# Node update: the order of DVE's factors and statistics in one step

## The diff under test

In DVE's loop over the steps, the factors of group n-2 come first in step n, then the statistics of group n. The dots stay last. No instruction is added or taken away.

```diff
                 for n in range(NG + 2):
-                    if n < NG:
-                        statistics(n)
                     if n >= 2:
                         factors(n - 2)
                     if n < NG:
+                        statistics(n)
                         dots(n)
```

## What the kernel has to compute

```python
n0 = xc * jax.lax.rsqrt(var + eps) * gamma0 + beta0        # o0, o1: linear outputs of the second graph layer
n1 = o1 * (jax.lax.rsqrt(nrm1 + eps) * gamma1)[None, :, None]
x = x + jnp.concatenate([n0, n1.reshape(n, 3 * C)], -1)
# what the fourth layer needs of it
y = (x - mean(x)) / jnp.sqrt(var(x) + eps)
weights = y @ wr + br
x = x + scatter(mlp(y[chosen]) * w_chosen) + y
```

## Where the time went without the edit

| what | us |
|---|---|
| time, median of three runs | 3351.96 |
| the profiled execution's own time | 3340.03 |
| its span | 3338.0 |
| PE busy | 2836.2 |
| DVE busy | 2348.2 |
| ACT busy | 1684.9 |
| first and last start of the residual's matmul in the stage | 2475.0, 2678.8 |

### Profiler output for the unedited kernel

One profiled execution on the slowest core, in us unless ns is written; L12 is line 12 of the kernel. 1 busy time (PEld: TensorE's weight loads), 2 busy tenths in 40 slices (PEclk: granted clock), 3 DMA queues, 4 the chain that ended last, 5 costly groups with the idle time before them and its releaser, 6 DMA issues. The chain is left out here.

```text
span 3338.0 us, 55017 instructions
## 1 busy us (share of the span) xinstructions
PE 2836.2 (85%) x19056; PEld 2533.6 (76%) x19056; DVE 2348.2 (70%) x5767; ACT 1684.9 (50%) x3514; POOL 1377.1 (41%) x1290
## 2 busy tenths in 40 slices
PE   7873897199999999999999488876988826999997
PEld 5763332199999999999999466655778826999997
DVE  6873564278888888888888477766966668555654
ACT  4652664145444544445444277756966610444443
POOL 7777267623434433443432445421101101555562
PEclk9986898599999999999999799997999958999999
DMA  8842784301121211221210223315756610111110
GB/s 249 237 101 86 188 205 126 110 23 61 53 75 59 76 58 64 67 91 50 73 34 21 71 87 104 113 37 170 245 167 203 196 70 10 37 45 45 42 46 29
DMA packets 146919, 319.29 MB, mean 96 GB/s; under 512 B 66972, under 2 KB 71694, under 8 KB 144000
## 3 DMA queue, kind: packets, MB, share of 16 engines
q1 hardware_dynamic: 80736, 150.44, 15.3%
q0 software_dynamic: 65280, 144.12, 13.5%
q10 hardware_dynamic: 624, 21.18, 1.8%
HBM read 228.61 MB, written 131.81 MB: 108 GB/s over the span
## 5 line engine op out<-in xcount | busy, mean ns | idle before, releaser
L1336 PE MATMUL bank<-moe_w_high,moe_h_high 128*128 128x256 f32 x1600 | 464.9, 291 | 14.2 <-DVE moe_h_low L1302 12.1
L1337 PE MATMUL bank<-moe_w_low,moe_h_high 128*128 128x256 f32 x1600 | 452.8, 283 | 0.0
L1338 PE MATMUL bank<-moe_w_high,moe_h_low 128*128 128x256 f32 x1600 | 452.7, 283 | 0.0
L1118 POOL DMA_INDIRECT scratch_X<-moe_rows,moe_tab x200 | 220.4, 1102 | 561.8 <-DVE moe_rows L1265 513.0
L1187 ACT ACTIVATE moe_h_raw<-bank,moe_b 128x320 f32<-128x320 f32 x640 | 335.0, 528 | 222.7 <-PE bank L1338 217.8
L1336 PE MATMUL bank<-moe_x_high,moe_w_high 128*128 128x320 f32 x1280 | 396.9, 310 | 2.4 <-DVE moe_x_low L1288 2.4
L1337 PE MATMUL bank<-moe_x_low,moe_w_high 128*128 128x320 f32 x1280 | 396.6, 310 | 0.0
L1338 PE MATMUL bank<-moe_x_high,moe_w_low 128*128 128x320 f32 x1280 | 396.5, 310 | 0.0
L1108 POOL DMA_INDIRECT moe_rows<-scratch_X,moe_tab x200 | 253.7, 1269 | 219.0 <-DMA moe_tab<-scratch_moe_table 157.3
L1336 PEld LDWEIGHTS bank<-moe_w_high,moe_h_high 128*128 128x128 f32 x1600 | 306.6, 192 | 20.2 <-DVE moe_h_low L1302 16.4
L1337 PEld LDWEIGHTS bank<-moe_w_low,moe_h_high 128*128 128x128 f32 x1600 | 307.1, 192 | 0.0
(11 more groups left out here) (388 smaller groups left out, 7805.1 us busy)
## 6 DMA issues: line engine op xcount, KB each, us to landing
rt_rows<-scratch_X SPq DMA_DIRECT2D x40, 512.0 KB, 7.2
scratch_D<-moe_zeros SPq DMA_DIRECT2D x40, 512.0 KB
ns_rows<-scratch_X SPq DMA_DIRECT2D x40, 512.0 KB
ns_dd<-scratch_D POOLq DMA_DIRECT2D x40, 512.0 KB, 4.9
nu_rows<-scratch_X SPq DMA_DIRECT2D x40, 512.0 KB, 4.2
out<-nu_base POOLq DMA_DIRECT2D x40, 512.0 KB
moe_w_raw<-in_moe_w SPq DMA_DIRECT2D x16, 1024.0 KB
rt_comp<-in_sh_row SPq DMA_DIRECT2D x80, 128.0 KB
```

The lines of the kernel that those rows point to most:

```text
L1118: pool.indirect_dma_start(out=DST, out_offset=bass.IndirectOffsetOnAxis(ap=entry(i, k, j, 0), axis=0), in_=rows[r][:, j, :], in_offset=Non ...
L1336: pe.matmul(out, a[0][sa], b[0][sb], start=start, stop=False)
L1337: pe.matmul(out, a[0][sa], b[1][sb], start=False, stop=False)
L1338: return pe.matmul(out, a[1][sa], b[0][sb], start=False, stop=stop)
```

## Timing with the edit

Run time went down by 0.93%.

The change makes the kernel faster: 3318.7 us, the median of four runs (3313.12 to 3327.92), against 3352.98 us of the kernel before in the same series. The ratio is 0.9907, with a 95% interval of 0.9882 to 0.9931, which is 23 to 40 us.

A forecast was written before the change was run, and what follows sets the result against it. The prediction took a two-group ring through TensorE, DVE and ACT to bound the stage. With TensorE the limit, 39 groups times 0.76 us (29 us) less 2 us saves 27 us: 3325 us, 8 times in 10 between 3316 and 3338.

The forecast's parts named there:

- the mechanism: Residual matmul stage: a ring over two groups, from sum through DVE and ACT to matmul, lasts 10.2 us, 5.1 a group.
- the saving in the stage: Residual matmul stage: TensorE becomes the limit at 4.37 us a group; 27 us saved, all of it kept.
- DVE's and ACT's own order: On DVE, the factors need nothing of group n-1 and stand behind its statistics only by program order.
- The size: Residual matmul stage: 39 groups times 0.76 us is 29 us, less 2 us for filling and draining: 27 us saved.
- The slack: Residual matmul stage: nt of group n+1 ready about 7.5 us after the sum of group n-2; TensorE wants it at 8.7.
- The strongest objection: Row and store transfers at 203 GB/s can't follow the 235 GB/s asked; the stage keeps its pace, 3350 us.

## Looking back

### Why the prediction was right

It forecast 3325 us, between 3316 and 3338, and the kernel took 3318.7 us against 3352.98 us before (ratio 0.9907, 0.9882 to 0.9931). The direction and the mechanism held, and the saving in the stage was sized within 1 us. By the medians it was 34 us, where 27 had been forecast.

**Main cause.** Before the change the stage was paced by a loop through three engines that spanned two groups: TensorE ended the sum of group n-1; DVE ran the statistics of that group and only then the factors of group n-3 (three small instructions that give the scale and offset of its rows); ACT made base of group n-3 (its output rows) and only then nt of group n+1 (the scaled linear outputs that TensorE adds next); TensorE waited for that nt. Two groups took 10.29 us, of which TensorE needed 8.74 and waited 1.32. The remaining 0.23 us are the restart: without a wait the next group's first matmul starts 0.16 us before the last one ends, and the first tile after a wait took 1.16 us instead of 1.09. The statistics (1.75 us) stood in that loop by DVE's program order alone. With the factors in front, the loop is shorter than TensorE's own work, and the stage went from 203.8 to 175.7 us between its first and last residual matmul: 28.1 us.

- **That the loop set the pace, and by which piece.** Three runs bear it out. With the factors moved behind the dots, so that DVE's dots stood in the loop as well, the kernel took 3405.45 us, 54 us more than before. With DVE's order left as it was, but a third nt buffer and nt made one group earlier on ACT, it took 3317.35 us, as fast as the change: DVE's order mattered through nt. With the new order, but DVE waiting for the newest group's sum ahead of the factors as it had before, it took 3314.84 us: the wait cost nothing, and what the loop could not hold were the statistics.
- **DVE's and ACT's own order.** The prediction took it that the factors stood behind the statistics by program order only. The square root that they wait for was indeed done long before them. ACT's square roots and DVE's reciprocal of the kernel before, from its timeline:

```profile
2567.52 0.30 ACT L2006 ACTIVATE nu_sd<-mv,eps 125x4 f32<-125x4 f32 x1
...
2571.89 0.29 ACT L2006 ACTIVATE nu_sd<-mv,eps 125x4 f32<-125x4 f32 x1
...
2574.16 0.15 DVE L2070 RECIPROCAL rs<-nu_sd 125x4 f32<-125x4 f32 x1
```

  The reciprocal at 2574.16 takes the square root made at 2567.52; the one at 2571.89 is of the next group. So its input was there at 2567.82, 6.3 us ahead. In between DVE was idle for 2.37 us, until the sum was there at 2572.41, and then ran the statistics for 1.75 us. The Trainium skill, page "TensorE: Matmul & The Clock Gate", section "Architectural detail: the array is 16× 32×32, not 1× 128×128", says that ACT and DVE are strict FIFO. By that rule a ready instruction can't pass a waiting one, and this trace agrees, with these 4.1 us.
- **The size.** Forecast were 39 groups times 0.76 us, put at 29 us, less 2 us for filling and draining, which rested on no row. The trace shows 28.1 us. The kernel before stalled at 18 such places after its start, and 18 times 1.55 us (10.29 less 8.74) are 28 us. So the gain came from 36 groups of 0.78 us each: the groups at the start had no stall of this kind in either kernel. The forecast counted three groups too many, and the 2 us taken off, though on no row, about make up for them; that the sum came so near is in part luck. Draining cost little: the stretch behind the last residual matmul went from 659.2 to 660.6 us.
- **The slack.** With the change, nt of group n+1 was forecast to be ready 7.5 us after the sum of group n-2, with TensorE wanting it at 8.7. It was there 1.6 us early, not 1.2: on the safe side.
- **The strongest objection,** that transfers at 203 GB/s and a share of 0.65 could not follow, did not come true: they ran at 239 GB/s with a share of 0.70, and rows landed in 3.6 us where they had taken 4.2.
- **What stays open.** The two profiled executions differ by 27 us, the medians by 34 us, in two series. Nothing outside the stage was found that gained: the stretches ahead and behind moved by 0.3 and 1.4 us. The 6 us between are within the interval of the ratio, and no run told whether they are real. They are also less than the scatter of unchanged code: ahead of the stage the changed kernel took 2474.7 us in one profiled execution and 2482.8 us in another.

The Trainium skill, page "Perfetto Trace Analysis", section "Optimization Strategy", says that the same gap repeated on the engine that should be saturated can mean too few buffers for the next tile. The traces agree, with a limit: a third nt buffer, used to make nt a group earlier, took the gap away, and so did moving three small instructions, without any buffer.

### What to carry to other kernels

Where one engine serves two groups in one step, look in the timeline for an instruction whose inputs were long there and which starts right after another one that had to wait; if something downstream waits for it, put it first. Work out the loop it stands in, from the end of one sum to the start of the matmul that it releases, and compare that with the busy engine's own time for as many groups as the loop spans: the gain ends where the loop becomes shorter than that, here after 1.55 of the 1.75 us, and a further cut buys nothing. Cutting the same loop at another engine, with a buffer more, was worth the same here, not more.

### What the runs showed of the hardware that was not expected

TensorE's stalls of 1.32 us before every second group left its clock at 1.00 over 120 us of the kernel before. With stalls of 2.71 us, in the kernel whose factors stood behind the dots (DVE's product with the routing vector), the granted clock fell to 0.50 (1.2 GHz) after most of them. After 13 of the 15 stalls that ended from 2530 to 2715 us it fell, not during the stall but 0.3 to 1.6 us after the matmuls had resumed, a different time in each loop; it stayed there for about 3.4 us and made two groups last 13.3 us instead of 11.67. After the other two it did not fall. So 1.4 us more of waiting in each loop cost about 3 us, and that kernel lost 54 us in all where 29 had been expected.

The Trainium skill, page "TensorE: Matmul & The Clock Gate", section "HAM oscillation — how this bites in real kernels", describes bursts of matmuls that each start at the lower clock after a wait for data. The trace agrees that repeated waits bring the lower clock back, with 0.50 in those stretches, and differs in that each of the bursts after those 15 stalls began at the full clock and fell later, if at all; one, at 2504.36 us near the start of the stage, did begin at 0.50.
